# Queries by feature, turned by VectorE's blocks, in a six-layer linear-attention kernel

## Chip, cores and metric

One core of one Trainium2 chip. The metric is the device time of one execution in microseconds (us); shown are the median of three runs of the kernel before, and one profiled execution of it. The engines are called PE (TensorE), DVE (VectorE), ACT (ScalarE), POOL (GpSimd) and SP (SyncE, which issues transfers).

## What is computed

Four sequences of 1024 tokens with 128 features go through six layers of linear attention with a feed-forward part; beside that, a router picks one of eight experts for each token, and its output gates the result.

```python
def _linear_attn(q, k, v):
    q = jax.nn.softmax(q, axis=-1)
    k = jax.nn.softmax(k, axis=-2)
    context = jnp.einsum('bhnd,bhne->bhde', k, v)
    return jnp.einsum('bhnd,bhde->bhne', q, context)
...
for i in range(DEPTH):
    xn = _layernorm(x, ln1_w[i], ln1_b[i])
    q = (xn @ wq[i]).reshape(b, t, h, dh).transpose(0, 2, 1, 3)
    ...
    attn = _linear_attn(q, k, v)
    x = attn @ wo[i] + bo[i] + x
    xn = _layernorm(x, ln2_w[i], ln2_b[i])
    hdn = xn @ w1[i]
    hdn = jnp.where(hdn >= 0, hdn, LEAKY_SLOPE * hdn)
    x = hdn @ w2[i] + x
...
x = x + s * _silu(experts(xn))
```

The softmax over the queries runs over the 16 features of a head, for each token; that over the keys runs over the tokens, for each feature.

## The kernel before

The work is cut into 24 items: item n is sequence n mod 4 in layer n // 4. Each engine has its own program, a list of steps written out by hand; a step waits on semaphores and runs in its place in the list. Items 0 to 9 have lists of their own, from there on a function `slot(s)` is called for s = 10 to 23, and a tail ends the program. In one slot several items are in work: the attention part of item s-1, the second norm of item s-2, the feed-forward parts of items s-3 and s-4, and the first norm of item s.

An item's way is this. The first norm: DVE takes statistics (`statistics1`), POOL makes the reciprocal deviation (`deviations1`), ACT normalises eight tiles of 128 tokens (`norm1`, four calls of two tiles). To have features on the partitions, DVE transposes blocks of 32x32 (`blocks_of_norm1`, L1634), and SP writes them to DRAM and reads them back as quadrants (`feature_major1`, L341 and L332); ACT applies weight and bias into `xnT` (L1044). PE multiplies keys by feature into `psT` (L580, two products of 128x512) and queries by token into `psM` (L592, eight products of 128x128).

The keys: DVE finds the maximum (L1650), ACT the exponential, PE transposes (L427), ACT copies out (`expkT`, L1077), PE sums (`key_sums`, L612), and small products make `mix` (128x128).

The queries: DVE takes the maximum of each head and token (`qmax`, L1657), subtracts it (`qe`, L1661), ACT takes the exponential (L1083), DVE the sums and reciprocals, POOL scales (`qsm`, L2176), PE transposes eight tiles into `psT` (`queries_by_feature`, L427), ACT copies them out (`qsmT`, L1090), and PE multiplies by `mix` (`attention`, L646), also in `psT`. DVE adds that to X (`add_attention`, L1609).

The second norm goes the same way as the first (L1644, `feature_major2`), and ACT and POOL split it into a high and a low part (`hidden_input`, `low_part`). The feed-forward part has eight chunks per item: PE makes a chunk (`hidden`, L432 to L434, three products), ACT scales it by the slope (`slope`, L990), DVE takes the larger (`leaky`, L1599), PE multiplies on (`output`, L538). There are two PSUM banks for the chunks, so chunk i waits for `leaky` of chunk i-2.

In slots 11 to 20 a group of expert tiles is done as well (`apply_expert`, L481; SP loads the group and stores the last one in `groups`). POOL scatters rows to DRAM in slots 6 to 9 and gathers them from slot 21 on, beside its other steps.

PE waits for keys and queries of an item as follows:

```python
pe.wait_ge(sig("xnT_ready"), n + 1)
if n > 0 and in_front(n - 1):
    pe.wait_ge(sig("expkT_ready"), n)
else:
    wait(pe, "x1_added", n)
```

The functions that the change touches, and what calls them:

## Time and profile before

| what | value |
|---|---|
| median of three runs | 591.29 us (590.0 to 592.04) |
| span of the profiled execution (first to last instruction) | 588.1 us |
| what lies between the two (its own time isn't given apart) | 3.2 us |
| PE matmul busy | 574.6 us, 98% |
| PE weight load busy | 512.2 us, 87% |
| DVE busy | 488.7 us, 83% |
| ACT busy | 434.7 us, 74% |
| POOL busy | 326.8 us, 56% |
| granted TensorE clock | 1.00 over the whole span |

Busy time is the union of an engine's instructions. Matmuls are pipelined and their ends are modelled, so what a piece of PE's work costs is read from the start of one piece to the start of the next. In a row of the timeline several like instructions are merged; a product in float32 is counted twice or more (x16 for eight products of 128x128, x4 for two of 128x512). In brackets stands how long the engine sat idle before the row, and what ended that.

### The profile page before, as it was taken

How to read it: one execution, taken by the hardware profiler on the slowest of the kernel's cores; microseconds unless marked ns; L12 is line 12 of the kernel's file. 1: busy time of each engine (PE TensorE's matmuls, PEld its weight loads, DVE VectorE, ACT ScalarE, POOL GpSimd, SP SyncE). 2: the span in 40 equal slices, each digit the busy share in tenths (PEclk: the TensorE clock that was granted, in tenths of full speed). 3: DMA queues.
4: the chain of work that ended last, by engine and by line, in shares of the span. 5: the costliest groups of instructions: out<-in, count | busy, mean ns of one | idle time of the engine just before them, and what ended most of it. 6: DMA issues, size and time to landing. Idle time of an engine off the chain costs nothing.

```text
span 588.1 us, 12233 instructions
## 1 busy us (share of the span) xinstructions
PE 574.6 (98%) x4157; PEld 512.2 (87%) x4157; DVE 488.7 (83%) x831; ACT 434.7 (74%) x764; POOL 326.8 (56%) x396
## 2 busy tenths in 40 slices
PE   7999999999999999999999999999999999999997
PEld 7899888888978989889889898898898898888887
DVE  4887898979878888889889888888898788788675
ACT  2679595875876877868868768768778687687762
POOL 6897145656853863441451542433524767877663
PEclk9999999999999999999999999999999999999999
DMA  8409242323323344445444435445452442432202
GB/s 268 120 12 327 75 161 82 128 91 124 130 86 118 104 130 144 120 132 164 124 136 156 128 127 164 110 154 151 113 164 68 120 148 83 126 130 62 79 37 108
DMA packets 75374, 73.57 MB, mean 125 GB/s; under 512 B 27312, under 2 KB 65584, under 8 KB 75312
## 3 DMA queue, kind: packets, MB, share of 16 engines
q1 hardware_dynamic: 72688, 68.51, 37.1%
q0 software_dynamic: 2048, 4.20, 2.4%
q8 instruction: 33, 0.54, 0.4%
q14 instruction: 29, 0.24, 0.1%
q10 hardware_dynamic: 576, 0.09, 0.1%
HBM read 40.26 MB, written 32.51 MB: 124 GB/s over the span
## 4 chain that ended last, share of the span: by engine, by line
PE 75%; POOL 8%; issue 5%; DVE 4%; DMA 3%; ACT 3%; SPq 1%; another core or an unknown queue 0%; ACTq 0%; DVEq 0%; POOLq 0%
PE psY L538 24%; PE psH L432 6%; PE psT L580 6%; PE psH L433 6%; PE psH L434 6%; PE psS L612 6%; PE psM L592 6%; PE psT L427 5%; PE psT L646 5%; PE psS L481 2%; POOL gate L2130 1%; POOL qsm L2176 1%; DMA turned<-through 1%; POOL gate L2111 1%; POOL rstd L2079 1%
## 5 line engine op out<-in xcount | busy, mean ns | idle before, releaser
L538 PE MATMUL psY<-w_all,hid 128*128 128x128 f32 x1504 | 183.4, 275 | 1.5 <-DVE hid L1599 0.8
L538 PEld LDWEIGHTS psY<-w_all,hid 128*128 128x128 f32 x1504 | 177.0, 192 | 4.9 <-issue 2.3
L1599 DVE TENSOR_TENSOR hid<-psH,hsl 128x512 f32<-128x512 f32 x191 | 126.9, 678 | 17.5 <-ACT hsl L990 16.3
L990 ACT ACTIVATE hsl<-psH 128x512 f32<-128x512 f32 x191 | 108.1, 591 | 36.4 <-PE psH L434 32.7
L2176 POOL TENSOR_TENSOR qsm<-qe,qrec 128x1024 f32<-128x1024 f32 x24 | 46.5, 1938 | 107.9 <-DVE qrec L1675 107.9
L2154 POOL TENSOR_TENSOR xn_lo<-xn,xn_hi 128x512 fp32r<-128x512 f32 x48 | 60.7, 1285 | 66.7 <-ACT xn_hi L1062 65.2
L432 PE MATMUL psH<-xn_hi,w_hi 128*128 128x512 f32 x191 | 85.7, 449 | 1.0 <-DVE hid L1599 1.0
L1028 ACT ACTIVATE xh<-X,shift,rstd 128x128 f32<-128x128 f32 x188 | 77.0, 483 | 7.5 <-POOL shift L2083 7.2
L433 PE MATMUL psH<-xn_hi,w_lo 128*128 128x512 f32 x191 | 75.6, 396 | 0.0
L434 PE MATMUL psH<-xn_lo,w_hi 128*128 128x512 f32 x191 | 75.3, 394 | 0.0
L2079 POOL TENSOR_TENSOR rstd<-veps,minus_half 128x8 f32<-128x8 f32 x44 | 73.3, 1666 | 0.0
L1016 ACT ACTIVATE xh<-X,shift,rstd 128x128 f32<-128x128 f32 x160 | 64.1, 488 | 3.7 <-issue 2.6
L1357 DVE BATCH_NORM_STATS2 st<-X 128x6 f32<-128x256 f32 x176 | 64.2, 419 | 1.1
L1044 ACT ACTIVATE xnT<-turned,lnp 128x1024 f32<-128x1024 f32 x20 | 24.9, 1243 | 45.0 <-DMA turned<-through 45.0
L592 PEld LDWEIGHTS psM<-wq_all,xnT 128*128 128x128 f32 x384 | 46.2, 192 | 7.8 <-issue 7.7
L580 PE MATMUL psT<-xnT,wk_all 128*128 128x512 f32 x96 | 45.9, 601 | 1.5 <-ACT xnT L1044 0.7
L612 PE MATMUL psS<-expkT,xh 128*128 128x128 f32 x384 | 47.2, 276 | 0.0
L592 PE MATMUL psM<-wq_all,xnT 128*128 128x128 f32 x384 | 46.8, 275 | 0.0
L612 PEld LDWEIGHTS psS<-expkT,xh 128*128 128x128 f32 x384 | 44.9, 192 | 1.3 <-ACT expkT L1077 0.9
L1650 DVE TENSOR_REDUCE negkmax<-psT 128x1 f32<-128x1024 f32 x24 | 29.3, 1222 | 19.3 <-PE psT L580 19.3
L646 PEld LDWEIGHTS psT<-mix,qsmT 128*128 128x128 f32 x352 | 41.2, 192 | 4.6 <-issue 3.7
L432 PEld LDWEIGHTS psH<-xn_hi,w_hi 128*128 128x128 f32 x191 | 36.2, 189 | 9.6 <-DVE hid L1599 2.5
(163 smaller groups left out, 997.5 us busy)
## 6 DMA issues: line engine op xcount, KB each, us to landing
through<-turn SPq DMA_DIRECT2D x22, 512.0 KB
turn<-through SPq DMA_DIRECT2D x88, 128.0 KB
through<-blocks SPq DMA_DIRECT2D x20, 512.0 KB
turned<-through SPq DMA_DIRECT2D x80, 128.0 KB
wb<-expert_rows SPq DMA_DIRECT2D x40, 128.0 KB, 2.0
sorted_x<-blocks SPq DMA_DIRECT2D x5, 512.0 KB, 5.5
xs_xsT<-sorted_x SPq DMA_DIRECT2D x40, 64.0 KB, 2.4
sorted_y<-ys SPq DMA_DIRECT2D x10, 256.0 KB, 2.4
```

Source lines behind the costliest of these rows:

```text
L432: nc.tensor.matmul(dst, hi_w, hi_x, start=True, stop=False)
L433: nc.tensor.matmul(dst, lo_w, hi_x, start=False, stop=False)
L434: return nc.tensor.matmul(dst, hi_w, lo_x, start=False, stop=True)
L538: last = nc.tensor.matmul(tile(psY, t), tile(hid[:, c, :], t), w2_all[:, n // NBATCH, c, :], start=(c == 0 and t == 0), stop=(c == NC - 1) ...
L580: last = nc.tensor.matmul(psT[:, h * HALF:(h + 1) * HALF], wk_all[:, n // NBATCH, :], xnT[:, h * HALF:(h + 1) * HALF], start=True, stop=True)
L592: last = nc.tensor.matmul(tile(psM, t), tile(xnT, t), wq_all[:, n // NBATCH, :], start=True, stop=True)
L612: last = nc.tensor.matmul(psS[:, 0:D], tile(xh1[:, n % 2, :], t), tile(expkT, t), start=(t == 0), stop=(t == NT - 1))
L646: last = nc.tensor.matmul(tile(attention_bank(n), t), tile(qsmT, t), mix[:, :], start=True, stop=True)
L990: nc.scalar.activation(hsl[:, i % 2, :], psH[:, i % 2, :], ACT.Copy, scale=SLOPE) \
L1028: last = nc.scalar.activation(tile(xh2, t), xb(X, n % NBATCH, t * P, P), ACT.Identity, bias=shift[:, 1, t:t + 1], scale=rstd[:, 1, t:t + 1])
L1599: nc.vector.tensor_tensor(hid[:, i % NC, :], psH[:, i % 2, :], hsl[:, i % 2, :], ALU.max) \
L2079: nc.gpsimd.tensor_tensor(rstd[:, norm, :], veps[:, norm, :], minus_half[:, :], ALU.pow) \
```

## The change

For items 0 to 3 nothing but the order changes. For items 4 to 23:

- PE multiplies the queries by feature, as the keys: two products of 128x512 into `psM`.
- DVE turns them by a transpose of 32x32 blocks from `psM` into `qe` (`turn_queries`, new). After that a partition holds, for one token in 32, 32 features of two heads side by side, so the maxima and sums over 16 features still run along the row.
- DVE takes the maximum from `qe`; POOL subtracts it (`lower_queries`, new), where DVE did.
- ACT's exponential, DVE's sums and POOL's scaling are as before.
- DVE turns `qsm` back by blocks into `qsmT` (`queries_by_feature` on DVE, new). PE's eight transposes and ACT's copy are gone.
- The attention product goes into `psM`, and keys wait for `expkT` alone.
- SP's two steps of a DRAM trip are functions of their own (`put`, `take`); from slot 10 on they stand in the same order as before.
- The lists of all engines are in new orders; ACT's exponentials all stand ahead of its first `silu`, as they did.

```diff
         def attention_bank(n):
-            return bank_pair(psH) if in_front(n) else psT[:, :]
+            if in_front(n):
+                return bank_pair(psH)
+            return psT[:, :] if n < NBATCH else psM[:, :]
...
             def keys(n):
...
-                    if n > 0 and in_front(n - 1):
+                    if n > 0 and (in_front(n - 1) or n > NBATCH):
                         pe.wait_ge(sig("expkT_ready"), n)
...
             def queries(n):
...
+                    else:
+                        if n == NBATCH:
+                            pe.wait_ge(sig("qe_ready"), NBATCH)
+                        else:
+                            pe.wait_ge(sig("x1_added"), n)
+                        for h in (0, 1):
+                            last = nc.tensor.matmul(psM[:, h * HALF:(h + 1) * HALF], wq_all[:, n // NBATCH, :],
+                                                    xnT[:, h * HALF:(h + 1) * HALF], start=True, stop=True)
...
             def exp_queries(n):
...
-                    act.wait_ge(sig("qe_ready"), n + 1)
+                    if in_layer0(n):
+                        act.wait_ge(sig("qe_ready"), n + 1)
+                    else:
+                        act.wait_ge(sig("q_lowered"), after_layer0(n) + 1)
...
+            def turn_queries(n):
+
+                if there(n) and not in_layer0(n):
+                    dve.wait_ge(sig("q_done"), n + 1)
+                    dve.wait_ge(sig("qsm_ready"), n)
+                    nc.vector.transpose(qe[:, :], psM[:, :]).then_inc(sig("q_turned"), 1)
...
+            def queries_by_feature(n):
+
+                if there(n) and not in_layer0(n):
+                    dve.wait_ge(sig("qsm_ready"), n + 1)
+                    dve.wait_ge(sig("attn_done"), n)
+                    nc.vector.transpose(qsmT[:, :], qsm[:, :]).then_inc(sig("qsmT_ready"), 1)
...
+            def lower_queries(n):
+
+                if there(n) and not in_layer0(n):
+                    pool.wait_ge(sig("qmax_ready"), n + 1)
+                    nc.gpsimd.tensor_tensor(by_head(qe[:, :]), by_head(qe[:, :]), over_head(qmax[:, :]),
+                                            ALU.subtract).then_inc(sig("q_lowered"), 1)
...
             def slot(s):
+                if s > 10:
+                    exp_queries(s - 2)
+                if s > 10:
+                    norm1(s - 1, 1)
...
-                exp_queries(s - 1)
-                norm1(s, 0)
...
```

**DVE, from the queries' maximum to the first norm's blocks of one slot.** (`hid` rows are `leaky`, `turn` is the second norm's blocks, `blocks` the first norm's.) Before:

```order
L1657 TENSOR_REDUCE qmax<-psM 128x64
L1661 TENSOR_TENSOR qe<-psM,qmax 128x1024
L1644 STREAM_TRANSPOSE turn<-xh 128x1024
L1599 TENSOR_TENSOR hid<-psH,hsl 128x512
L1668 TENSOR_REDUCE qsum<-qe 128x64
L1683 TENSOR_SCALAR gT<-psS,lnp 128x128
L1675 RECIPROCAL qrec<-qsum 128x64
L1677 RECIPROCAL krec<-ksum 128x1
L1599 TENSOR_TENSOR hid<-psH,hsl 128x512
L1692 TENSOR_TENSOR ctxT<-psS,head_mask 128x128
L1634 STREAM_TRANSPOSE blocks<-xh 128x1024
L1599 TENSOR_TENSOR hid<-psH,hsl 128x512
```

and now, from the turn on:

```order
L1719 STREAM_TRANSPOSE qe<-psM 128x1024
L1730 TENSOR_REDUCE qmax<-qe 128x64
L1705 STREAM_TRANSPOSE turn<-xh 128x1024
L1660 TENSOR_TENSOR hid<-psH,hsl 128x512
L1581 STREAM_TRANSPOSE xs_xsT<-xs_xsT 128x512
L1660 TENSOR_TENSOR hid<-psH,hsl 128x512
L1764 TENSOR_SCALAR gT<-psS,lnp 128x128
L1749 TENSOR_REDUCE qsum<-qe 128x64
L1756 RECIPROCAL qrec<-qsum 128x64
L1758 RECIPROCAL krec<-ksum 128x1
L1773 TENSOR_TENSOR ctxT<-psS,head_mask 128x128
L1695 STREAM_TRANSPOSE blocks<-xh 128x1024
```

The subtraction is gone from DVE, the turn stands ahead of the maximum, and behind the blocks come `leaky` of chunks 4 and 5, `mix`, and the transpose of `qsm`; the block transpose of the expert rows has moved in from the start of the next slot.

**ACT, from the copy of expkT to the next second-norm input.** (`hsl` rows are `slope`, `xh` rows here `norm1` by tile.) Before:

```order
L1077 ACTIVATE expkT<-psT 128x1024
L1083 ACTIVATE qe<-qe 128x1024
L1016 ACTIVATE xh<-X,shift,rstd 128x128 x8
L990 ACTIVATE hsl<-psH 128x512 x2
L1090 ACTIVATE qsmT<-psT 128x1024
L990 ACTIVATE hsl<-psH 128x512 x2
L1058 ACTIVATE xn<-turn,lnp 128x1024
```

and now:

```order
L1123 ACTIVATE expkT<-psT 128x1024
L1036 ACTIVATE hsl<-psH 128x512
L1062 ACTIVATE xh<-X,shift,rstd 128x128 x2
L1132 ACTIVATE qe<-qe 128x1024
L1062 ACTIVATE xh<-X,shift,rstd 128x128 x6
L1036 ACTIVATE hsl<-psH 128x512 x3
L1104 ACTIVATE xn<-turn,lnp 128x1024
```

One slope and two tiles of the first norm have moved ahead of the exponential, the copy `qsmT` is gone, and the slope of chunk 7 has moved behind the second norm's input.

**PE, from the third output product of a slot to the next keys.** (`psY` rows are `output`, `psH` rows `hidden`, `xs_xsT` the expert product.) Now:

```order
L571 MATMUL psY<-w_all,hid 128x128 x4
L465 MATMUL psH<-xn_hi,w_hi 128x512
L466 MATMUL psH<-xn_hi,w_lo 128x512
L467 MATMUL psH<-xn_lo,w_hi 128x512
...
L514 MATMUL psS<-wb,xs_xsT 128x128 x4
L689 MATMUL psM<-mix,qsmT 128x128 x8
L571 MATMUL psY<-w_all,hid 128x128 x8
L465 MATMUL psH<-xn_hi,w_hi 128x512
...
L571 MATMUL psY<-w_all,hid 128x128 x8
L614 MATMUL psT<-xnT,wk_all 128x512 x2
L635 MATMUL psM<-xnT,wq_all 128x512 x2
```

The eight transposes of `qsm` that stood ahead of hidden chunks 6 and 7 are gone, the expert product stands ahead of the attention product where it stood behind all four outputs, and two hidden chunks divide the four outputs.

## Rows read from the trace of the kernel before

**Rows 1.** Windows by keys of items 4, 9, 10, 20, 21, 22, 23: busy time by engine.

```profile
core 0: us, PE busy (x) PEld busy (x) DVE busy (x) ACT busy (x) POOL busy (x), PEclk, DMA share, GB/s
96.89:213.72 116.83, 114.42 (x809) 100.10 (x808) 97.79 (x165) 89.02 (x161) 77.62 (x89) 1.00 0.33 110
...
237.39:466.54 229.15, 228.82 (x1674) 205.88 (x1672) 198.76 (x321) 179.17 (x321) 95.26 (x117) 1.00 0.47 136
466.54:489.50 22.96, 22.70 (x160) 19.76 (x160) 18.84 (x30) 17.82 (x33) 16.79 (x20) 1.00 0.36 115
489.50:512.42 22.92, 22.71 (x161) 19.76 (x161) 19.39 (x31) 17.84 (x33) 18.27 (x21) 1.00 0.39 116
512.42:536.92 24.50, 24.31 (x177) 21.70 (x177) 18.37 (x28) 19.26 (x35) 17.89 (x20) 1.00 0.33 103
```

**Rows 2.** Timeline of PE, one slot (keys of item 17 to those of 18): start, length.

```profile
398.06 1.88 PE L580 MATMUL psT<-xnT,wk_all 128*128 128x512 f32 x4
399.78 1.95 PE L592 MATMUL psM<-wq_all,xnT 128*128 128x128 f32 x16
...
411.03 1.04 PE L427 MATMUL psT<-ident,qsm 128*128 128x128 f32 x8
411.83 0.48 PE L432 MATMUL psH<-xn_hi,w_hi 128*128 128x512 f32 x1
...
413.31 1.99 PE L646 MATMUL psT<-mix,qsmT 128*128 128x128 f32 x16
415.13 3.74 PE L538 MATMUL psY<-w_all,hid 128*128 128x128 f32 x32
418.71 1.06 PE L481 MATMUL psS<-wb,xs_xsT 128*128 128x128 f32 x8
419.52 0.48 PE L432 MATMUL psH<-xn_hi,w_hi 128*128 128x512 f32 x1
...
421.00 0.59 PE L580 MATMUL psT<-xnT,wk_all 128*128 128x512 f32 x1
```

**Rows 3.** Timeline of DVE, ACT and POOL in that slot.

```profile
401.76 1.22 DVE L1657 TENSOR_REDUCE qmax<-psM 128x64 f32<-128x1024 f32 x1
403.02 1.22 DVE L1661 TENSOR_TENSOR qe<-psM,qmax 128x1024 f32<-128x1024 f32 x1
...
404.97 1.06 ACT L1083 ACTIVATE qe<-qe 128x1024 f32<-128x1024 f32 x1
405.92 3.18 ACT L1016 ACTIVATE xh<-X,shift,rstd 128x128 f32<-128x128 f32 x8
...
408.50 1.94 POOL L2176 TENSOR_TENSOR qsm<-qe,qrec 128x1024 f32<-128x1024 f32 x1 [7.54 <-DVE qrec L1675]
...
409.14 1.24 DVE L1634 STREAM_TRANSPOSE blocks<-xh 128x1024 f32<-128x1024 f32 x1
410.30 0.65 DVE L1599 TENSOR_TENSOR hid<-psH,hsl 128x512 f32<-128x512 f32 x1
```

**Rows 4.** Timeline of SP's issues and ACT's xnT: longest, middle and shortest trip.

```profile
387.45 0.34 SPq L341 DMA_DIRECT2D through<-blocks  x1
...
396.60 1.25 ACT L1044 ACTIVATE xnT<-turned,lnp 128x1024 f32<-128x1024 f32 x1 [3.23 <-DMA turned<-through]
...
410.41 0.34 SPq L341 DMA_DIRECT2D through<-blocks  x1
...
418.86 1.24 ACT L1044 ACTIVATE xnT<-turned,lnp 128x1024 f32<-128x1024 f32 x1 [2.54 <-DMA turned<-through]
...
526.12 0.34 SPq L341 DMA_DIRECT2D through<-blocks  x1
528.75 1.73 SPq L332 DMA_DIRECT2D turned<-through  x4
...
533.55 1.24 ACT L1044 ACTIVATE xnT<-turned,lnp 128x1024 f32<-128x1024 f32 x1 [2.16 <-DMA turned<-through]
```

**Rows 5.** Timeline of PE at the keys of item 20.

```profile
466.54 1.98 PE L580 MATMUL psT<-xnT,wk_all 128*128 128x512 f32 x4 [0.33 <-ACT xnT L1044]
```

**Rows 6.** Groups by line and form, POOL: busy, mean ns of one.

```profile
L2196 POOL TENSOR_TENSOR xraw<-xraw,gate 128x1024 f32<-128x1024 f32 x3 | 7.1, 2375 | 1.6 <-DVE gate L1552 1.6
```

910 lines of the change are left out of this document (496 added, 414 removed).

## Prediction

> **What bounds the kernel now.** I read the busy table by stretches first [rows 1]. From the keys of item 10 to those of item 20 TensorE (PE) is busy 228.82 of 229.15 us, VectorE (DVE) 198.76, ScalarE (ACT) 179.17, GpSimd (POOL) 95.26: ten slots of 22.915 us, and PE is the fullest engine. The granted clock is 1.00 (2.4 GHz) in these stretches, so nothing is to be had there. Then PE's own rows of one slot [rows 2]: each piece starts where the one before ends, from the keys at 398.06 to the next keys at 421.00, 22.94 us. But busy PE is not proof that PE sets the time, so I followed the one chain that returns to itself once per slot [rows 3, 4]: keys and queries, maximum, subtraction, exponential, the eight norm-1 tiles that ScalarE does behind it, DVE's blocks, the DMA trip through DRAM, xnT, the next keys. From the keys at 398.06 (call it K) the blocks' DMA is issued at 410.41, K+12.35; xnT starts 8.45 later and takes 1.24; with 0.05 for the release the next keys could start at K+22.1. The slot is 22.94, so the chain has 0.84 us to spare, and the gain is capped by it. In three later slots [rows 1] there is no expert product on PE (0.81 us, [rows 2]), and still two of them take 22.96 and 22.92 us: there the chain decides already: the keys of [rows 5] had to wait 0.33 us for xnT.
>
> The span is 588.1 us; the median of the runs shown is 591.29, 3.2 more. I sum changes against the span and add them to the median.
>
> **Part by part, for items 4 to 23.** *Queries by feature*: two products of 128x512 in the place of eight of 128x128, the same columns in all. The keys have that form and take 1.72 us from start to start [rows 2]; I take the same for the queries, and no gain.
> *Transposes of qsm on PE*: gone, 411.83-411.03 = 0.80 us an item [rows 2]; 20 items are 16.0 us of PE, and this is the most that the change can give. Their copy out of PSUM on ScalarE goes too; ScalarE had slack, so nothing.
> *DVE*: one subtraction less, two block transposes more. A full-width operation takes 1.16 from start to start [rows 3], so DVE gains 1.16 a slot: 19.88 becomes 21.0 of some 22.8. It fits, with less cover. A block transpose out of PSUM isn't shown; one out of SBUF is 1.24, a reduction out of PSUM 1.22 [rows 3]. I take 1.24; at worst an extra full pass, 2.4.
> *GpSimd*: `lower_queries` isn't shown; `qsm<-qe,qrec` has its shape and operands and takes 1.94 [rows 3]; I take that. A bound below is DVE's 1.22 for the same subtraction, above 2.4 (a GpSimd pass of that width with two full operands takes 2.375 [rows 6]). The Trainium skill, GPSIMD Engine Reference, section 4.1, states that two-input elementwise work takes GpSimd about twice as long as VectorE: by an estimate from that, 2.44, each of the ten slots found below would be 0.5 longer and the time 591.1. The row says 1.6 times, and I go by the row.
> *Orders.* The last-slot order has ScalarE do one norm-1 tile pair before the exponential and six tiles after it, then the slopes of chunks 4 and 5; DVE does the blocks before `leaky` of chunk 4; PE waits for that `leaky` at hidden chunk 6.
>
> **The new slot, walked from K.** Queries start K+1.72 and are out at K+3.60 (1.88 as the keys [rows 2]). Turn: 3.64 to 4.88. Maximum: 4.92 to 6.14. GpSimd takes off the maximum: 6.23 to 8.17 (a release took 0.04 between qmax and qe [rows 3]; I allow 0.05 to 0.1 between engines). Exponential: from 8.24; the next tile starts 0.95 later, at 9.19 [rows 3], and six tiles of 3.18/8 = 0.40 end at 11.67. Blocks: 11.71 to 12.95; DMA issued at K+12.98, against 12.35 before. `leaky` of chunk 4 starts 1.16 after the blocks, at 12.87, and takes 0.65 [rows 3]: hidden chunk 6 at K+13.58. Behind that PE has hidden 6 and 7 (1.48), the expert product (0.81), attention (1.82), four outputs (3.58) and two hidden chunks (1.48) [rows 2]: next keys at K+22.75. If PE never waited, its work would be 22.94-0.80 = 22.14. So **two waits take back three quarters of the 0.80**: the key sums wait for the copy of expkT, with one output product as cover where there were two, and chunk 6 waits for the blocks (22.75-22.14 = 0.61 together).
> The DMA trip is the second limit: keys not before 12.98 + trip + 1.29. Over items 11 to 23, thirteen trips from issue to xnT, the shortest is 7.43, the longest 9.15 [rows 4], the median 8.12. Up to 8.48 it is hidden; four of thirteen were longer (8.56, 8.77, 8.91, 9.15), on average 0.11 a slot. So a slot is 22.86 against 22.915.
>
> **Sum.** Ten slots: -0.5. Items 4 to 9, 116.83 us with PE busy 114.42 [rows 1]: five times 0.80 is 4.0 of PE; the same waits exist, spacing is uneven, I take half, -2.0 (between 0 and -4.0). Item 9 to 10: one transpose, half of it, -0.4. Items 20 to 23, 70.38 us [rows 1]: no expert product there, so the wait for chunk 6 comes 0.8 before it hurts and the DMA sets 12.98+8.12+1.29 = 22.4; but POOL is busy 17 to 18 us there with gathers and gets 1.94 more in the same queue: -1.5 (between +1 and -2.4). After item 23's keys: PE has filler from items 21 and 22, -0.8. The first 96.89 us: the work of layer 0 is untouched, only its order; 0, within 3 either way. Total -5.2: span 582.9, **time 586.1**.
>
> **Rivals.**
> *PE alone sets the time.* If tiles, slopes and blocks come earlier than I walked, all 20 transposes are won: 591.29-16.0 = 575.3. For it: PE is without gaps over 229 us [rows 1, 2]. Against it: the walk's waits, all from durations that hardly vary.
> *The DMA trip becomes the wait, and it is slower.* SP sends a group's transfers behind `ys`. Before, that was after xnT had landed; now `expert_bias` stands ahead of the attention sum, and the store of 256 KB and the loads of the next group follow directly on the four quadrants, at K+17.9, while these are still landing. 512 KB took 2.63 us from issue to the next leg's issue (526.12 to 528.75 [rows 4]), so 256 KB sharing the engines add 1.3: a trip of 9.45, a slot of 23.7, ten slots +8.1; with the other terms (-4.7) that is +3.4: 594.7. It decides from a trip of 9.3 on, where ten slots lose 4.7+1.8. Against it: all of these are on one queue, the quadrants ahead.
> *Nothing is won.* The three slots without the expert product show PE time taken away for nothing [rows 1, 5]; if the chain holds everywhere as there, the median stays, 591.3. The Trainium skill, Perfetto Trace Analysis, section Identifying the Most-Contended Engine, says that matmul busy is a poor measure of TensorE's limit and weight-load busy a good one; by that rule PE has 23 us free in the ten slots (PEld 205.88 of 229.15) and its relief is worth nothing. The back-to-back starts speak against the rule here, the later slots for it.
>
> **How the numbers follow.** Forecast 0.47, PE alone 0.20, DMA trip 0.18, nothing 0.15. A measurement of this kernel can tell about 0.3%, 1.8 us, from no change. Faster is 0.47+0.20 = 0.67, within 0.15, slower 0.18. The forecast's own range is 582 to 589.5 (halves of the unknown terms). The range for eight in ten goes from 576, which takes in most of PE alone, to 594.7, the DMA rival's price.
>
> **What would show it.** In the changed profile: keys to keys of items 10 to 20 at 22.8 to 22.9; PE idle some 0.5 a slot, split between psS products (released by expkT) and hidden chunk 6 (by DVE's hid); GpSimd's subtraction at 1.94; the turn at 1.24; blocks issued at K+13.0. It is wrong if PE shows no waits there (slots of 22.15), if keys wait for xnT in most slots with trips over 9, or if the early part moves by more than 4 us.

## The result, and the profile after

The changed kernel takes 594.41 us (median of five runs, 593.45 to 594.62), the kernel before beside it 590.88 (589.51 to 592.04): a ratio of 1.0056, 95% interval 1.0031 to 1.008. It is **slower by half a per cent**, where the forecast was 586.1 and faster. The profiled execution spans 591.7 us against 588.1, +3.6.

The windows of the changed kernel, cut at the same keys as [rows 1], with one more from the keys of item 23 to the end:

```profile
97.39:217.13 119.74, 109.50 (x701) 89.61 (x699) 106.15 (x168) 83.70 (x154) 85.64 (x91) 1.00 0.34 109
239.85:466.44 226.59, 223.84 (x1475) 189.87 (x1474) 208.63 (x330) 170.32 (x310) 113.41 (x125) 1.00 0.46 135
466.44:488.94 22.50, 21.85 (x143) 18.16 (x142) 19.65 (x31) 17.13 (x32) 17.98 (x21) 1.00 0.38 118
488.94:512.00 23.06, 22.11 (x143) 18.02 (x141) 20.36 (x32) 16.88 (x32) 20.29 (x22) 1.00 0.39 116
512.00:535.76 23.76, 22.96 (x146) 18.77 (x145) 19.14 (x29) 17.39 (x33) 19.97 (x21) 1.00 0.35 106
535.76:591.70 55.94, 48.86 (x319) 42.26 (x317) 40.89 (x59) 29.73 (x49) 36.31 (x26) 0.97 0.19 67
```

Two stretches ate more than the even slots gave. The ten slots fell by 2.56 us. Items 4 to 9 rose by 2.91, although PE has 4.92 us less to do there: its idle time went from 2.4 to 10.2 us. From item 23's keys to the end it was 588.1-536.92 = 51.18 and is 55.94, +4.76. Items 20 to 23 give -1.06, item 9 to 10 -0.95, the start +0.5; together +3.6.

**The even slot went nearly as walked.** One slot of the changed kernel, from the keys at 398.54 (K), in the timelines of DVE, POOL, ACT, SP and PE:

```profile
402.17 1.25 DVE L1719 STREAM_TRANSPOSE qe<-psM 128x1024 f32<-128x1024 f32 x1 [0.36 <-PE psM L635]
...
404.76 1.94 POOL L2274 TENSOR_TENSOR qe<-qe,qmax 128x1024 f32<-128x1024 f32 x1 [1.47 <-DVE qmax L1730]
...
406.72 1.06 ACT L1132 ACTIVATE qe<-qe 128x1024 f32<-128x1024 f32 x1
...
411.40 0.34 SPq L350 DMA_DIRECT2D through<-blocks  x1
...
404.24 1.06 PE L571 MATMUL psY<-w_all,hid 128*128 128x128 f32 x8
405.52 2.05 PE L655 MATMUL psS<-expkT,xh 128*128 128x128 f32 x16 [0.22 <-ACT expkT L1123]
```

The turn out of PSUM takes 1.25 (1.24 was assumed), GpSimd's subtraction 1.94, the exponential starts at K+8.18 (8.24), the blocks go out at K+12.86 (12.98). PE waits for expkT as forecast; an output product of this kind takes 0.89 from start to start, so the wait costs 405.52-404.24-0.89 = 0.39.

**The end.** DVE, POOL and PE of the changed kernel in the last 17 us (the row in brackets is what an engine stood for):

```profile
575.16 2.36 DVE L1622 TENSOR_TENSOR X<-gate,X 128x1024 f32<-128x1024 f32 x1 [0.25 <-ACT gate L1028]
...
581.00 2.75 DVE L1634 TENSOR_TENSOR xraw<-xraw,gate 128x512 f32<-128x512 f32 x1 [0.55 <-POOL xraw L2299]
583.67 0.41 DVE L1651 TENSOR_TENSOR hid<-psT,hsl 128x256 f32<-128x256 f32 x1
...
571.70 4.74 POOL L2305 TENSOR_TENSOR xraw<-xraw,gate 128x1024 f32<-128x1024 f32 x2
577.60 3.29 POOL L2299 TENSOR_TENSOR xraw<-xraw,X 128x1024 f32<-128x1024 f32 x1 [1.16 <-DVE X L1622]
580.85 2.35 POOL L2305 TENSOR_TENSOR xraw<-xraw,gate 128x1024 f32<-128x1024 f32 x1
...
579.31 0.49 PE L465 MATMUL psH<-xn_hi,w_hi 128*128 128x512 f32 x1 [0.80 <-DVE hid L1660]
...
584.74 1.22 PE L598 MATMUL psY<-w_all,hid 128*128 128x128 f32 x4 [1.96 <-DVE hid L1660]
```

The same two instructions in the kernel before:

```profile
567.42 1.22 DVE L1561 TENSOR_TENSOR X<-gate,X 128x1024 f32<-128x1024 f32 x1
...
579.78 0.69 DVE L1573 TENSOR_TENSOR xraw<-xraw,gate 128x512 f32<-128x512 f32 x1
```

The gating (gathers, weighting, silu, the products with the gate, GpSimd's additions) now comes last. DVE's product of batch 3 starts at 575.16; in the kernel before it started at 567.42 and took 1.22. The sum at 581.00 takes 2.75; it took 0.69 before. In the changed kernel both overlap a GpSimd row, and 575.16 + 2.36 = 577.52 is 1.08 behind the end of POOL's 571.70 + 4.74, and 581.00 + 2.75 is 0.55 behind the end of 580.85 + 2.35: little less than the instruction needs by itself. It looks as if the instruction that came later stood until the earlier had ended. The last hidden chunks are queued behind that sum on DVE, and PE waits 1.96 us.

**Items 4 to 6.** The same pattern, again with DVE, POOL and PE of the changed kernel:

```profile
103.03 1.90 DVE L1540 TENSOR_TENSOR first_row<-first_row,pad_before 128x8 f32<-128x8 f32 x1
...
102.86 2.04 POOL L2274 TENSOR_TENSOR qe<-qe,qmax 128x1024 f32<-128x1024 f32 x1 [3.06 <-DVE qmax L1730]
...
106.31 0.50 PE L465 MATMUL psH<-xn_hi,w_hi 128*128 128x512 f32 x1 [1.51 <-DVE hid L1660]
...
127.57 2.15 DVE L1797 TENSOR_SCALAR bvm<-eighths,psS 128x128 f32<-128x128 f32 x1
...
127.67 1.95 POOL L2274 TENSOR_TENSOR qe<-qe,qmax 128x1024 f32<-128x1024 f32 x1
...
133.23 0.50 PE L465 MATMUL psH<-xn_hi,w_hi 128*128 128x512 f32 x1 [1.29 <-DVE hid L1660]
...
135.49 1.95 DVE L1597 CAST w_hi<-w_all 128x512 fp32r<-128x512 f32 x1
...
135.04 1.93 POOL L2285 TENSOR_TENSOR qsm<-qe,qrec 128x1024 f32<-128x1024 f32 x1 [3.00 <-DVE qrec L1756]
...
137.75 0.49 PE L663 MATMUL psS<-gT,wv_all 128*128 128x128 f32 x2 [0.88 <-DVE gT L1764]
```

An operation on 128x8 elements takes 1.90 us, beside the new subtraction. The three waits of PE that follow are 3.68 us, half of the added idle time.

One more thing differs in this stretch. The new lists moved the router's last steps on DVE (from `first_row` to `row_index`) behind item 4's keys. The end of these steps and GpSimd's first scatter, in the kernel before (keys of item 4 at 96.89):

```profile
97.19 0.18 DVE L1495 CAST row_index<-row 128x32 uint32<-128x32 f32 x1
...
98.71 1.24 POOL L2122 DMA_INDIRECT sorted_x<-gate,row_index  x1 [0.66 <-issue]
```

and in the changed kernel (keys of item 4 at 97.39):

```profile
107.08 0.18 DVE L1556 CAST row_index<-row 128x32 uint32<-128x32 f32 x1
...
107.56 1.24 POOL L2221 DMA_INDIRECT sorted_x<-gate,row_index  x1 [2.65 <-DVE row_index L1556]
```

So the 32 scatters start 10.17 us after item 4's keys and not 1.82, and DVE has router steps in a stretch where the kernel before had next to none. No run puts these steps back ahead of the keys, so what that costs is open.

### The profile page after: what moved, and what is told of

It is laid out like the page before. It is cut to its first block, busy times and chain, and to the rows that moved or that the text cites. A ratio compares the mean times of both kernels' runs of the same rounds, so it can differ in the third digit from the quotient of the medians.

```text
span 591.7 us, 11433 instructions
## 1 busy us (share of the span) xinstructions
PE 565.9 (96%) x3757; PEld 481.4 (81%) x3757; DVE 512.2 (87%) x851; ACT 417.4 (71%) x744; POOL 366.5 (62%) x416
## 4 chain that ended last, share of the span: by engine, by line
PE 64%; POOL 9%; issue 8%; DVE 7%; ACT 7%; DMA 3%; SPq 1%; ACTq 0%; DVEq 0%; POOLq 0%
PE psY L571 16%; PE psH L465 6%; PE psT L614 5%; PE psS L655 5%; PE psH L466 5%; PE psH L467 5%; PE psM L689 5%; PE psM L635 4%; PE psT L460 3%; POOL rstd L2178 2%; POOL gate L2229 2%; ACT xh L1062 2%; PE psM L521 2%; DVE hid L1660 2%; ACT expkT L1123 2%
## 5 line engine op out<-in xcount | busy, mean ns | idle before, releaser
L571 PE MATMUL psY<-w_all,hid 128*128 128x128 f32 x1504 | 190.6, 275 | 0.2 <-DVE hid L1660 0.2
L571 PEld LDWEIGHTS psY<-w_all,hid 128*128 128x128 f32 x1504 | 183.2, 192 | 8.2 <-issue 2.4
L1036 ACT ACTIVATE hsl<-psH 128x512 f32<-128x512 f32 x191 | 111.8, 588 | 100.7 <-PE psH L467 100.0
L465 PE MATMUL psH<-xn_hi,w_hi 128*128 128x512 f32 x191 | 92.7, 485 | 7.8 <-DVE hid L1660 5.0
L1074 ACT ACTIVATE xh<-X,shift,rstd 128x128 f32<-128x128 f32 x188 | 77.1, 482 | 15.1 <-POOL shift L2182 15.1
L1062 ACT ACTIVATE xh<-X,shift,rstd 128x128 f32<-128x128 f32 x160 | 66.2, 483 | 4.2 <-POOL shift L2182 2.4
L2274 POOL TENSOR_TENSOR qe<-qe,qmax 128x1024 f32<-128x1024 f32 x20 | 38.8, 1940 | 22.1 <-DVE qmax L1730 21.9
L2173 POOL TENSOR_SCALAR veps<-st 128x8 f32<-128x8 f32 x44 | 8.8, 200 | 61.6 <-DVE st L1418 60.7
L467 PEld LDWEIGHTS psH<-xn_lo,w_hi 128*128 128x128 f32 x191 | 35.8, 188 | 8.7
L689 PE MATMUL psM<-mix,qsmT 128*128 128x128 f32 x320 | 39.4, 276 | 2.1 <-DVE qsmT L1743 2.0
L689 PEld LDWEIGHTS psM<-mix,qsmT 128*128 128x128 f32 x320 | 37.5, 192 | 4.6 <-issue 4.3
```

Source lines behind the costliest of these rows:

```text
L465: nc.tensor.matmul(dst, hi_w, hi_x, start=True, stop=False)
L467: return nc.tensor.matmul(dst, hi_w, lo_x, start=False, stop=True)
L571: last = nc.tensor.matmul(tile(psY, t), tile(hid[:, c, :], t), w2_all[:, n // NBATCH, c, :], start=(c == 0 and t == 0), stop=(c == NC - 1) ...
L689: last = nc.tensor.matmul(tile(attention_bank(n), t), tile(qsmT, t), mix[:, :], start=True, stop=True)
L1036: nc.scalar.activation(hsl[:, i % 2, :], psH[:, i % 2, :], ACT.Copy, scale=SLOPE) \
L1062: last = nc.scalar.activation(tile(xh1[:, n % 2, :], t), xb(src, n % NBATCH, t * P, P), ACT.Identity, bias=to, scale=by)
```

## The experiments

Theory A: both losses come from the new order lists, and the waits at their places can be had back. Theory B: the new queries load VectorE and lengthen the chain, wherever things stand. The stretches of all runs, from their traces in us (4-7 is from the keys of item 4 to those of item 7, and so on), and the ratio of the time to the kernel before on the same chip:

| kernel | 4-7 | 4-9 | 10-20 | 20-23 | 23-end | ratio, 95% interval |
|---|---|---|---|---|---|---|
| before | 72.46 | 116.83 | 229.15 | 70.38 | 51.18 | |
| changed | 74.63 | 119.74 | 226.59 | 69.32 | 55.94 | 1.0056 (1.0031 to 1.008) |
| changed_again | 74.63 | 120.42 | 227.20 | 70.58 | 55.39 | 1.0054 (1.0037 to 1.007) |
| tail_gates | 74.60 | 120.08 | 225.98 | 71.14 | 56.03 | 1.009 (1.0068 to 1.0112) |
| tail_wait | 74.59 | 121.12 | 226.72 | 70.35 | 53.93 | 1.0042 (1.0024 to 1.006) |
| before_late | 72.21 | 116.40 | 230.18 | 69.89 | 56.33 | 1.0096 (1.007 to 1.0122) |
| tail2 | 74.63 | 121.21 | 226.39 | 69.55 | 52.29 | 1.0014 (0.9997 to 1.0031) |
| early_moved | 74.52 | 121.05 | 226.21 | 71.01 | 54.67 | 1.0063 (1.0037 to 1.0088) |
| early3 | 72.89 | 118.90 | 226.62 | 70.51 | 54.63 | 1.0024 (1.0007 to 1.0041) |
| q_on_dve | 75.58 | 122.26 | 235.02 | 70.76 | 54.22 | 1.0234 (1.0208 to 1.0261) |
| slot_cover | 74.64 | 120.12 | 226.81 | 69.81 | 54.63 | 1.0066 (1.0043 to 1.0088) |
| pe_turns | 74.65 | 120.31 | 232.70 | 69.75 | 54.67 | 1.0145 (1.0123 to 1.0167) |
| both4 | 73.06 | 119.73 | 226.39 | 69.77 | 52.28 | 0.9995 (0.998 to 1.0009) |
| both4_sp | 73.06 | 119.31 | 226.11 | 70.26 | 52.37 | 0.9991 (0.9971 to 1.0011) |
| both5 | 74.04 | 122.36 | 226.08 | 69.49 | 52.29 | 0.9993 (0.9978 to 1.0009) |
| both6 | 73.08 | 121.46 | 227.42 | 69.84 | 52.31 | 1.0031 (1.0016 to 1.0047) |
| before_noscatter | 71.63 | 115.79 | 229.72 | 70.80 | 51.21 | 0.999 (0.9967 to 1.0012) |
| after_noscatter | 72.07 | 116.86 | 227.29 | 71.42 | 54.57 | 0.9982 (0.9966 to 0.9999) |

Where the code is unchanged, 4-7 repeats within 0.1 us, 4-9 lies between 119.7 and 121.2, 20-23 between 69.3 and 71.1, the end between 54.6 and 55.9. Much of this spread is TensorE's clock: the two samples of 4-9 above 121 (tail_wait, tail2) and the two ends above 55 (changed, changed_again) have some 3 us at half the clock behind a wait of PE, the others none while PE works. At full clock 4-9 is 119.7 to 120.4, the end 54.6 to 54.7. The stretch 4-9 of early_moved, q_on_dve, both5 and both6 and the end of before_late hold such a piece too (the last section shows two of these pieces).

### The end

**before_late.** The kernel before with the gating of the end placed as in the change. GpSimd's list (ScalarE's silu and VectorE's gate products are moved to match):

```diff
-move_rows(24, 0) low_part(21, 0) low_part(21, 1) deviations2(22) move_rows(24, 1) move_rows(24, 2)
-weigh(1) scale_queries(23) weigh(2) move_rows(24, 3) low_part(22, 0) low_part(22, 1) weigh(3)
-deviations2(23) add_input(0, 1) low_part(23, 0) low_part(23, 1) add_last_input() add_input(1, 2)
+low_part(21, 0) deviations2(22) move_rows(24, 0) low_part(21, 1) weigh(1) scale_queries(23) weigh(2)
+move_rows(24, 1) low_part(22, 0) low_part(22, 1) deviations2(23) move_rows(24, 2) move_rows(24, 3)
+low_part(23, 0) weigh(3) low_part(23, 1) add_input(0, 1) add_input(1, 2) add_last_input()
 add_input(2, 4)
```

> The kernel before, its queries untouched, with the gating of the end placed late, as in the changed kernel (gathers, weighting, silu, gate products, additions). Theory A (the place of the gating alone makes the end longer): from item 23's keys to the end 51.2 us become 54 to 57, the time rises by 3 to 5.5 us. Theory B (the end is longer because of the queries' new chain): within 1 us of the kernel before.

Measured: the end takes 56.33, +5.15, of which some 1.4 is TensorE at half its clock behind a wait of 2.53 us for DVE's `hid`; the time +0.96%. The queries are the old ones, so the place of the gating alone makes a loss as large as the changed kernel's.

**tail_wait.** One wait more:

```diff
             pool.wait_ge(sig("gated"), count)
+            if b == 2:
+                pool.wait_ge(sig("last_out_ready"), 1)
```

> The changed kernel with one wait more and nothing moved: GpSimd's last addition (batch 2) starts only when VectorE's sum of the first half of batch 3 is done. Theory A, part 2 (two instructions on SBUF operands, one of VectorE and one of GpSimd, do not run beside each other: the later one stands until the other has ended): that sum takes 0.7 us and not 2.75, hid of the last chunks comes 2.0 earlier, TensorE's wait of 1.96 falls to under 0.3, and the time falls by 1.7 to 2.7 us, the rest being the products after the wait at their earlier pace. Rival C (the sum is slow because of its operand in xraw, or because output stores use the same memory): the sum still takes over 2 us and the time stays within 0.5 us.

Measured: the end is 53.93, 2.0 less than in the changed kernel's profile, but only 0.7 less than in its samples at full clock. The time, 592.7 us, is 0.14% nearer to the kernel before than the changed kernel's, which the intervals don't separate; the trace shows what went. The sum of the first half of batch 3 on DVE in tail_wait, and GpSimd's addition behind it:

```profile
582.51 0.69 DVE L1634 TENSOR_TENSOR xraw<-xraw,gate 128x512 f32<-128x512 f32 x1 [0.55 <-POOL xraw L2299]
...
583.35 2.35 POOL L2307 TENSOR_TENSOR xraw<-xraw,gate 128x1024 f32<-128x1024 f32 x1 [0.94 <-DVE xraw L1634]
```

0.69 in the place of 2.75, with the same operands: the length came from the overlap, rival C falls. Its other half, the output stores, falls too: the DMA share beside the sum of 2.75 us was 0.00, and in tail_gates the sum took 0.69 beside a share of 1.01. PE's wait of 1.96 is gone, and DVE's last instruction of all starts 49.81 us after item 23's keys (51.89 in early_moved, which has the wait and full clock). Only 0.7 of these 2.1 reach the end: it comes 3.7 us behind that instruction's end in place of 2.4. GpSimd's addition, and so its store, is 1.0 us later, ahead of the last stores in SP's queue; that this is the reason isn't shown.

**tail_gates.** The changed kernel with the early gating; GpSimd's list from `low_part(21, 1)` on, and where ScalarE's silu of batch 3 now stands (VectorE's gate products are moved to match):

```diff
-lower_queries(23) weigh(1) scale_queries(23) weigh(2) move_rows(24, 1) low_part(22, 0) low_part(22, 1)
-deviations2(23) move_rows(24, 2) move_rows(24, 3) low_part(23, 0) weigh(3) low_part(23, 1)
-add_input(0, 1) add_input(1, 2) add_last_input()
+move_rows(24, 1) lower_queries(23) move_rows(24, 2) scale_queries(23) weigh(1) move_rows(24, 3)
+low_part(22, 0) low_part(22, 1) weigh(2) deviations2(23) weigh(3) add_input(0, 1)
+low_part(23, 0) low_part(23, 1) add_last_input() add_input(1, 2)
...
 silu(1) slope(22, 5)
+silu(3)
 hidden_input(23)
```

> The changed kernel with its gating of the last layer's end placed as in the kernel before: GpSimd's last gathers and the weighting of batch 3 ahead of item 23's second low parts, ScalarE's silu of batch 3 ten instructions earlier, VectorE's gate products ahead of the last four chunk pairs, GpSimd's addition for batch 3 first. The queries are untouched. Theory A (the end is longer because this gating chain was moved late and ends on VectorE ahead of the last hidden chunks): from the keys of item 23 to the end 55.9 us become 50.5 to 52, the time falls by 4 to 5.5 us, to about 589.5; VectorE's gate product of batch 3 takes 1.2 and not 2.36, its last sum 0.7 and not 2.75, and TensorE does not wait 1.96 us for the last hidden chunk. Theory B (the end is longer because item 23's own chain now goes through GpSimd and VectorE has two more transposes): less than 1.5 us is won, and the waits for VectorE's hid stay.

Measured: 56.03, nothing won; the ratio is 0.3% above the changed kernel's, and the intervals overlap. Two rows of DVE in tail_gates tell why:

```profile
564.29 3.00 DVE L1452 TENSOR_SCALAR xh<-X,rstd,shift 128x128 f32<-128x128 f32 x4
...
572.80 1.71 DVE L1622 TENSOR_TENSOR X<-gate,X 128x1024 f32<-128x1024 f32 x1 [2.58 <-ACT gate L1028]
```

The sum at the end took 0.69 as forecast, but silu is counted, the one of batch 3 had been placed ahead of batch 2, and the gate product stood for the fourth. And four tiles of the norm took 3.00 us (1.11 in the changed kernel) beside GpSimd's addition at 564.06. The first is a fault of this edit alone; the kernel before has the second as well (2.57 at 562.00, beside GpSimd's addition at 561.34).

**tail2.** The same with both mended, `gate_last` two steps later on VectorE and `weigh(2)` behind `deviations2(23)` on GpSimd, against tail_gates:

```diff
     pool.wait_ge(sig(f"gathered_{b}"), 16 * NT)
...
+    if b == NBATCH - 1:
+        pool.wait_ge(sig("last_xh2_ready"), 1)
...
+silu(1)
 slope(22, 0)
...
-silu(1) slope(22, 5) silu(3) hidden_input(23) slope(22, 6) slope(22, 7) silu(2)
+silu(2) slope(22, 5) hidden_input(23) slope(22, 6) slope(22, 7) silu(3)
```

> The changed kernel with the end's gating early again, as in tail_gates, and two things mended that the trace of tail_gates showed: silu stays in the order of its count (batch 3 last; there VectorE stood 2.58 us for a silu of batch 2 that was placed later), and GpSimd's weighting of batch 3 starts only when VectorE's last four tiles of norm 2 are out (there they took 3.00 us beside GpSimd's addition, 1.11 in the changed kernel). Theory A (the place of the gating made the end longer): from item 23's keys to the end 51.5 to 53 us, against 55.9 in the changed kernel and 56.0 in tail_gates; no wait of TensorE over 1 us in the last 20 us; the time about 3 to 4.5 us below the changed kernel. Theory B (with the new queries the end stays long wherever the gating is): 55 us or more.

Measured: 52.29, in the range, and 0.4% nearer to the kernel before. PE still waits twice, 0.76 for a low part and 0.74 for gT; the kernel before has two waits of 0.8 and 0.5 there, so what makes the last 1.1 against 51.18 isn't shown.

### Items 4 to 9

**early_moved.**

```diff
+first_rows()
 blocks_of_norm2(3) query_maxima(4)
-first_rows()
...
-value_bias(5)
 blocks_of_norm2(4) blocks_of_norm1(6)
+value_bias(5)
...
-stage_w1(1)
 scale_key_sums(5) mask_context(5) queries_by_feature(5) finish_mix(5)
+stage_w1(1)
```

> The changed kernel with three of VectorE's instructions moved a few places, nothing else: first_rows ahead of the queries' maximum of item 4, value_bias of item 5 behind the two block transposes that followed it, stage_w1 of layer 1 behind item 5's mix. In the trace of the changed kernel they take 1.90, 2.15 and 1.95 us, each until GpSimd's subtraction or scaling beside it ends, and TensorE then waits 1.51, 1.29 and 0.88 us. Theory A (VectorE stands behind GpSimd there): they take 0.2, 0.3 and 0.65, the three waits go, and items 4 to 9 fall from 119.7 to 116.5 to 117.5 us, the time by 2 to 3.5 us. Theory B (VectorE has simply 1.2 us more an item in a stretch where it is 89 per cent busy): its work is the same, so waits for hid of that size turn up a few chunks later and the time falls by less than 1 us.

Measured: first_row 0.16, bvm 0.25, w_hi 0.62 us, and PE's three waits fall from 3.68 to 1.31 (0.87, none, 0.44). The keys of item 6 come 43.08 us after those of item 4 (45.40), 2.3 won. Then it is lost: at item 7 the sum is 74.52 against 74.63. POOL's split of w1 came later with stage_w1, the low part of item 4 stood behind it, and PE waited 1.25 us at the first hidden chunk of item 4. So the three waits were real, and the forecast for the stretch missed.

**early3.**

```diff
+leaky(2, 3)
 first_rows()
-leaky(2, 3) rows_of_tokens() leaky(2, 4) leaky(2, 5)
+leaky(2, 4) rows_of_tokens() leaky(2, 5)
...
-output_bias(5) sum_reciprocals(5) leaky(3, 6) stage_w1(1)
+output_bias(5) stage_w1(1) sum_reciprocals(5) leaky(3, 6)
...
 lower_queries(8)
-deviations1(9) low_part(6, 1)
+low_part(6, 1) deviations1(9)
```

and value_bias(5) as above.

> The changed kernel with four places moved in items 4 to 8: leaky of item 2's chunk 3 ahead of first_rows and chunk 4 ahead of rows_of_tokens, value_bias of item 5 behind the two block transposes, stage_w1 of layer 1 ahead of the reciprocals (so that GpSimd's split of it is not behind them, which cost early_moved 1.25 us at hidden chunk 0 of item 4), and GpSimd's second low part of item 6 ahead of item 9's deviations (TensorE waited 1.80 us for it). Theory A (the stretch lost its gain because VectorE and TensorE stand behind GpSimd's instructions): keys of item 6 come 43.0 to 43.8 us after those of item 4 (45.4 in the changed kernel, 43.1 in early_moved), keys of item 9 116.0 to 118.3 after (119.7), the time is 1.5 to 3.5 us below the changed kernel. Theory B (VectorE's added work sets the stretch): keys of item 9 119 us or more after those of item 4.

Measured: 43.65 to item 6, 72.89 to item 7 (-1.74), 118.90 to item 9, between the two theories; the time 0.3% nearer to the kernel before than the changed kernel's. The wait of 1.80 for item 6's low part went, and one of 1.49 for ctxT came 3 us later.

**both4** joins tail2 and early3 and moves six more places in items 4 to 9:

```diff
 leaky(2, 4)
+output_bias(4)
 rows_of_tokens() leaky(2, 5)
-output_bias(4)
...
-leaky(5, 3) key_maxima(7)
+key_maxima(7) leaky(5, 3)
...
-key_sums(7) context(7) mixing(7) output(5, 4) output(5, 5)
+key_sums(7) output(5, 4) context(7) output(5, 5) mixing(7)
...
-blocks_of_norm2(7) leaky(6, 2) query_sums(8) sum_reciprocals(8) leaky(6, 3) mask_context(8)
+leaky(6, 2) blocks_of_norm2(7) query_sums(8) mask_context(8) sum_reciprocals(8) leaky(6, 3)
...
-norm1(9, 0) norm1(9, 1) slope(6, 3)
+slope(6, 3) norm1(9, 0) norm1(9, 1)
```

> The changed kernel with the end of tail2, the four moves of early3 and six more that the trace of early3 asks for in items 4 to 9: output_bias of item 4 ahead of rows_of_tokens (TensorE's key sums waited 0.91 us for it), the key maximum of item 7 one leaky earlier (0.81 for expk), an output product of item 5 between the key sums and the value product of item 7 (0.82 for gT and ctxT), and for item 8 the head mask ahead of the reciprocals, leaky ahead of the block transposes, ScalarE's slope ahead of two norm tiles (1.49 and 0.74). Theory A (both ends lost their gain to the order of the instructions, and it can be had back): keys of item 9 115.5 to 117.5 us after those of item 4, from item 23's keys to the end 51.5 to 53, the time 586 to 588.5 where the kernel before has 590, faster than both. Theory B: the two repairs do not add, as VectorE is at its limit in items 4 to 9 (keys of item 9 still 118.5 or more after those of item 4): 588.5 to 590.5.

Measured: the same time as the kernel before. The end kept its gain, the stretch did not: 119.73. PE waited 2.04 us for xnT at the keys of item 8. SP's issues in both4:

```profile
176.07 0.34 SPq L350 DMA_DIRECT2D through<-blocks  x1
180.74 0.34 SPq L365 DMA_DIRECT2D through<-turn  x1
181.17 2.24 SPq L341 DMA_DIRECT2D turned<-through  x4
```

**both4_sp** puts SP's order back:

```diff
-put1(8) put2(6) take1(8) take2(6)
+put1(8) take1(8) put2(6) take2(6)
```

> both4 with one line of SyncE's order put back as in the kernel before: the four loads of item 8's turned norm 1 go ahead of the store of item 6's norm-2 blocks. In both4 (and in the changed kernel) the store of item 8's blocks goes at 176.07, the loads only at 181.17, behind item 6's store at 180.74, which waits for VectorE's turn; in the kernel before the loads go 2.6 us after the store. TensorE then waits 2.04 us for xnT at the keys of item 8. Theory A, part 3 (SyncE's new order holds item 8, so that what is won ahead of it is lost there): xnT of item 8 comes 2.0 to 2.6 us earlier, the wait goes, keys of item 9 come 117.2 to 118.7 us after those of item 4 (119.7 in both4), the time falls by 1 to 2 us against both4. Rival F (14 of GpSimd's scatters, issued in that time, load the DMA engines and make the trip long): the trip stays over 10.5 us from the block transposes' end to xnT, and the wait stays over 1.5.

SP's issues and xnT in both4_sp:

```profile
176.00 0.34 SPq L350 DMA_DIRECT2D through<-blocks  x1
178.67 1.76 SPq L341 DMA_DIRECT2D turned<-through  x4
...
183.60 1.24 ACT L1090 ACTIVATE xnT<-turned,lnp 128x1024 f32<-128x1024 f32 x1 [2.61 <-DMA turned<-through]
```

xnT comes 4.3 us earlier (187.90 in both4) with as many scatters beside it (ten from 174 to 190): SP's order was the cause of that wait, rival F falls. (In the changed kernel itself PE had no wait for xnT in this stretch; SP's order holds it only once the waits ahead are gone.) Yet item 9 comes only 0.4 earlier. ACT now stood 3.83 us for another trip ahead of the keys' exponential, and PE 1.72 for that.

**both5** and **both6** took the next places, each on both4_sp; both5 (three places):

```diff
 move_rows(6, 0)
-move_rows(6, 1)
 scale_queries(4) low_part(3, 0) deviations1(6) low_part(3, 1) deviations2(4)
+move_rows(6, 1)
...
-blocks_of_norm1(7) leaky(4, 5)
+leaky(4, 5) blocks_of_norm1(7)
...
-exp_queries(7) exp_keys(7)
+exp_keys(7) exp_queries(7)
```

and both6:

```diff
-hidden_input(6) exp_keys(8)
+exp_keys(8) hidden_input(6)
```

> both4_sp with four more places of items 4 to 8 moved: GpSimd's second pair of scatters behind item 3's low parts (TensorE waited 1.48 us for one in both4), leaky of item 4's chunk 5 ahead of the block transposes of item 7 (0.86), ScalarE's exponential of the keys of item 7 ahead of that of its queries (0.82). Theory A: keys of item 9 115.0 to 117.5 us after those of item 4, the time 586 to 589 where the kernel before has 590, faster than both kernels. Theory B (VectorE's load sets the stretch): 118 us or more, and the time stays within 0.2% of the kernel before.

> both4_sp with ScalarE's exponential of the keys of item 8 ahead of item 6's hidden input, which stands 3.83 us for a DMA trip in both4_sp while TensorE waits 1.72 us for that exponential. Theory O (in items 4 to 9 one in-order queue after another holds TensorE, and each wait can be had by order): the wait goes, keys of item 9 117.3 to 118.6 us after those of item 4 (119.3 in both4_sp), time 588.5 to 589.7 where the kernel before has 590.3. Theory B (no place is left): the wait returns at hidden chunk 0 of item 6 for its low part, 119 us or more.

Both failed: 122.36 and 121.46, each with some 3.5 us at a granted clock of 0.56 to 0.58 behind a wait at 194 us, so not all of that is the order's. In both5 bvm fell beside the subtraction again (129.04, 1.96 us). In both6 the wait came back as 2.47 for item 6's low part, as its theory B had it.

**before_noscatter, after_noscatter.** Both kernels without the 32 scatters, so that the experts see rows of zeros (SP's wait for them becomes a wait for the zeroed rows):

```diff
-    scatter(range(8 * (s - 6) + 2 * quarter, 8 * (s - 6) + 2 * quarter + 2))
+    pass
```

> The kernel before with GpSimd's 32 scatters of token rows left out (the experts then work on rows of zeros; what follows is done as before), as the other half of after_noscatter. Its items 4 to 9 take 116.4 to 116.8 us with TensorE idle 2.4: all theories expect 115.3 to 117, as little was waited for there.

> The changed kernel with GpSimd's 32 scatters of token rows left out in the same way. Theory P (items 4 to 9 lose their gain because GpSimd's queue, with 32 scatters of about 1.27 us each, has no room for the new subtraction, so that low parts, subtraction and SyncE's trips come late): keys of item 9 117.3 us or less after those of item 4, 119.5 to 121.2 with the scatters. Theory O (the order lists of the other engines, and VectorE behind GpSimd's arithmetic, set it): 118.8 us or more.

Measured: the stretch falls by 2.9 to 3.6 us in the changed kernel (from 119.7 to 120.4 at full clock to 116.86) and by 0.6 to 1.0 in the kernel before (to 115.79). So most of the difference goes with the scatters, as theory P's number has it, and 1.07 us is left. How they cost it isn't shown: with them go their places in GpSimd's queue and their transfers, which these runs don't tell apart. PE's longest wait in this stretch of the changed kernel, 1.80 for item 6's low part, is 1.94 without them, so late low parts, which theory P names, are not the way. Of the three waits behind GpSimd's arithmetic, two are still there without scatters (1.50 and 0.88).

### The even slots

**pe_turns** puts TensorE's time back:

```diff
 mixing(s - 1)
 output(s - 3, 3)
+for t in range(NT):
+    nc.tensor.transpose(tile(psT, t), ident[:, :], ident[:, :])
 hidden(s - 3, 6)
```

> The changed kernel with eight transposes on TensorE put back in each slot of items 9 to 22 where the transposes of qsm were, between an output product and hidden chunk 6; they turn the identity into a free part of psT and nobody reads them, so that only TensorE's time is added, 0.80 us a slot. Theory A (TensorE sets the slots, but for the 0.5 us that the waits for expkT and at chunk 6 take): 0.65 to 0.80 of it comes through, the ten slots rise by 6.5 to 8 us, the time by 9 to 11.5. Rival (the chain through exponential, blocks and DMA sets them, and what the change took off TensorE was worth nothing): the ten slots rise by less than 3 us.

Measured: 232.70, 5.5 to 6.7 above the samples, 0.55 to 0.67 of each 0.80: somewhat less than theory A wanted, and far from its rival. TensorE sets most of these slots' length. Items 20 to 23 stayed within the samples' spread (69.75) with the same transposes added, so there TensorE's time is worth little or nothing.

**slot_cover.**

```diff
 output(s - 3, 0)
+output(s - 3, 1)
 key_sums(s - 1)
-output(s - 3, 1)
```

> The changed kernel with one output product more ahead of the key sums in every even slot, as the kernel before had it. The walk says that the changed slot loses some 0.4 us where the key sums wait for expkT (a wait of 0.22 in the waits' view, 0.39 in starts) and 0.1 to 0.15 at hidden chunk 6. Theory A (that is all that is left of the 0.80): if the second product covers it and the value products behind the key sums do not then wait for gT, a slot falls from 22.66 to 22.3 and the ten slots by 3 us. Theory E (the loss only moves, as gT then has no cover): a wait for gT of 0.3 to 0.6 appears, the slot stays within 0.1 of 22.66 or rises.

PE's waits in the ten slots of slot_cover (line, releaser: us in total, times, longest):

```profile
PE psS L663 <- DVE gT L1764: 4.4, 10, 0.4
```

Theory E: the wait for expkT is gone, one of 0.44 for gT stands in its place, the slots stay at 226.81.

**q_on_dve** has the subtraction back on VectorE, behind the maximum:

```diff
+    nc.vector.tensor_tensor(by_head(qe[:, :]), by_head(qe[:, :]), over_head(qmax[:, :]),
+                            ALU.subtract).then_inc(sig("q_lowered"), 1)
...
-    nc.gpsimd.tensor_tensor(by_head(qe[:, :]), by_head(qe[:, :]), over_head(qmax[:, :]),
-                            ALU.subtract).then_inc(sig("q_lowered"), 1)
```

> The changed kernel with the subtraction of the maximum back on VectorE behind the maximum, GpSimd's taken out. Theory A (VectorE has little room, GpSimd's part is worth its place in the even slots): VectorE's work rises by 1.16 to 22.0 us a slot, hidden chunk 6 and the key sums wait for it, a slot is 22.8 to 23.3 against 22.66, and the time rises by 2 to 8 us over the changed kernel. Rival D (GpSimd's subtraction is what made the change slower: 0.8 us longer in the chain, and VectorE standing behind it): the slots stay at 22.6 to 22.7, items 4 to 9 fall by 2 us or more, the time falls.

Measured: +1.8% over the changed kernel, slots of 23.50 us, more than was expected. PE's waits in its ten slots:

```profile
PE psS L663 <- DVE gT L1768: 6.3, 9, 0.7
PE psS L655 <- ACT expkT L1123: 2.2, 10, 0.2
```

GpSimd's part is worth its place; rival D falls. In items 4 to 9 VectorE has 5.8 us more work (five items of 1.16), and the stretch, 122.26, is about 2 longer, with some 3 us at half clock in it. That speaks against VectorE's load alone as what holds that stretch, but GpSimd's subtraction went at the same time, so it isn't shown.

**changed_again** is a second sample.

> The changed kernel itself, beside the others on the same chip: 592.5 to 594.5 us. Its trace gives a second sample of the stretches: items 4 to 9 119.5 to 121.3 us, ten slots 226.0 to 226.8, from item 23's keys to the end 54.6 to 56, all theories alike.

## Why the prediction was wrong, step by step

- **The step that failed most** is the last term but one of the sum: "After item 23's keys: PE has filler from items 21 and 22, -0.8". It is +4.76 (3.5 to 4.8 in the samples, 3.5 at full clock). The change moved the gating chain behind item 23's norm, and the step priced PE's filler and not what DVE and POOL had queued. PE's last chunks are behind DVE's sum, which is behind POOL. before_late shows it without the new queries (+5.15), tail2 wins 2.3 to 3.7 of it back. That the profile has 4.76 and not 3.5 is TensorE's clock behind PE's wait, which the step had no term for and which not every execution has.
- **"Items 4 to 9 ... I take half, -2.0"** failed as well: +2.9 (to +4.4; to +3.6 at full clock). PE's work fell by the full 4.9, its waits rose by 7.8. GpSimd's queue holds 32 scatters there and DVE is 89% busy, and I had taken the even slots' waits for this stretch. Shown: three waits behind GpSimd's arithmetic (2.3 us up to item 6), and 2.9 to 3.6 us that go with the scatters. Open: how the scatters cost that, what the router's steps cost behind item 4's keys, and a list of steps that keeps the gains to item 9. The best here is 118.90.
- **Ten slots, -0.5**: the mechanism held, the size was off; measured -2.56 (227.4 to 226.0 in the samples). Blocks went out 0.12 earlier than walked, PE lost about 0.5 a slot to the two waits and not 0.61, and the long trips did not show: PE waited for xnT in none of the ten slots (in changed_again 0.7 us in all). The walk itself, the turn at 1.24 and the subtraction at 1.94 stand.
- **The Trainium skill**, GPSIMD Engine Reference, section 4.1, would have had the subtraction at about 2.44 by the estimate in the prediction; the row says 1.94, 1.6 times VectorE's 1.22, and the measurement decides. Perfetto Trace Analysis, section Identifying the Most-Contended Engine, would call the slots free for 0.80 us more of TensorE, with weight loads busy 189.87 of 226.59; pe_turns shows that some three quarters of that time come through, so here the back-to-back starts were the better measure.
- **Items 20 to 23, -1.5**: -1.06 in the profile, but 69.3 to 71.1 over the samples against 69.9 and 70.4 for the old queries: nothing that can be told. In pe_turns, too, TensorE's added time doesn't show there.
- **The rivals.** The DMA rival had the sign, but not the reason: the keys waited for no trip in the ten slots. "PE alone" fails on the wait for expkT in each slot, "nothing is won" holds for items 20 to 23 alone.

No version that does all the work is told from the kernel before as faster: both4_sp, with both ends mended, has 0.9991 (0.9971 to 1.0011). The 2.6 us of the ten slots stay in it, and items 4 to 9 and the end still give them back.

## What to carry to other kernels

A change of order lists is priced at its ends as well as in its steady part: walk the last chain of the program and the stretch with extra work row by row, on the engines that PE waits for. Ask of every instruction put on GpSimd which VectorE instructions on SBUF operands stand beside it, since a tiny one can wait two microseconds and hold all that is queued behind it. And an in-order queue that is given back one wait often hands it to the next: follow the gain to the end of the stretch before it is counted.
